# Two graph layers in single-precision pairs: y formed as [channel, node] without transposes, softmax sums from rows, x1 + mix summed in PSUM

### Which function is being tuned?

```python
# x [32, 256, 512] (batch, channel, node), adj [256, 256], N = 512 nodes
h = relu(layernorm(x))                               # over the last axis
q, k = wq @ h, wk @ h                                # per batch, [512] each
att = softmax(leaky_relu(q[None, :] + k[:, None]))   # [512, 512], rows m, sums over n
y = einsum('cn,mn->cm', h, att)
x1 = x + relu(adj @ y + bm[:, None])
h = relu(layernorm(x1))                              # [256, 512]
z_l, z_g, v = h @ W_lang.T, h @ W_grav.T, h @ W_V.T
A_l = relu(cosine(z_l, z_l)) * not_eye
A_g = exp(-dist2(z_g, z_g) / (2 * sigma**2)) * not_eye
K = w * rows_to_one(A_l * adj) + (1 - w) * rows_to_one(A_g * adj)
out = x1 + (K @ v) @ W_O.T
```

### What was edited?

y is formed with the channels on the partitions: the stationary operand is a part of (adj @ h)^T, and the weights of the 512 nodes are the moving one. The two columns of ones are no longer read there, except for batch 0. The sums come from VectorE instead: for each of four groups of 128 rows of the softmax, one instruction over 512 columns with an accumulated output. The inverse sums go to DRAM and come back on all partitions as a row, by which VectorE scales y, in place of ScalarE. ScalarE copies x1 into the PSUM banks of the mix, the mix is added onto it, and ScalarE copies the sum out; before, VectorE added x1 to the mix. The relu and bias of the distances and the scaling of K_g go from VectorE to ScalarE. Several subtractions of 512 columns become one of 1024 or 2048. The work on h of a batch goes one turn ahead (b+3), x has five buffers instead of four, and the order of a turn is new on every engine. The core of the diff:

```diff
-            def weighted(c, tiles):
+            def weighted(c):
...
-                        nc.tensor.matmul(dst, pw_hi[:, j, ms], gt_hi[:, j, :], start=(j == 0), stop=False)
-                        nc.tensor.matmul(dst, pw_hi[:, j, ms], gt_lo[:, j, :], start=False, stop=False)
-                        last = nc.tensor.matmul(dst, pw_lo[:, j, ms], gt_hi[:, j, :], start=False, stop=(j == FT - 1))
+                for r in range(RT):
+                    rs = slice(r * P, (r + 1) * P)
+                    dst = bank[Y_BANK[r]][:, :]
...
+                        nc.tensor.matmul(dst, gt_hi[:, j, rs], pw_hi[:, j, :], start=(j == 0), stop=False)
+                        nc.tensor.matmul(dst, gt_hi[:, j, rs], pw_lo[:, j, :], start=False, stop=False)
+                        last = nc.tensor.matmul(dst, gt_lo[:, j, rs], pw_hi[:, j, :], start=False, stop=(j == FT - 1))
+                    last.then_inc(s.y_done, 1)
...
+            def turn(b, adj):                        # TensorE
+                a, c, e = after(b, 2), after(b, 1), after(b, -1)
+                project_both(b)
+                pe.wait_ge(s.gt_lo_done, FT * (c.n + 1))
+                if b.n > 1:
+                    pe.wait_ge(s.added, RT * e.n)
+                weighted(c)
+                pe.wait_ge(s.tg_lo_done, 2 * (b.n + 1))
+                if adj:
+                    adj_h(a, (0, 1))
+                pe.wait_ge(s.tl_lo_done, 2 * (b.n + 1))
+                if adj:
+                    adj_h(a, (2, 3))
+                pe.wait_ge(s.al_done, b.n)
+                pe.wait_ge(s.dist_done, b.n)
                 half_gram(b, 0)
-                transpose_y(c)
                 half_gram(b, 1)
+                if adj:
+                    pe.wait_ge(s.gt_lo_done, FT * a.n + 2)
+                values(b, 0)
+                transpose_k(e)
                 turn_over(b)
+                if adj:
+                    pe.wait_ge(s.gt_lo_done, FT * (a.n + 1))
                 transpose_h2(c)
+                pe.wait_ge(s.kt_lo_done, b.n)
+                pe.wait_ge(s.x1_in_out, RT * b.n)
+                mix(e, 0)
+                mix(e, 1)
                 values(b, 1)
...
+            def x1_into_out(b):                      # ScalarE
+                act.wait_ge(s.x1_done, RT * (b.n + 1))
+                act.wait_ge(s.y_scaled, RT * (b.n + 2))
+                for r in range(RT):
+                    nc.scalar.copy(bank[OUT_BANK[r]][:, :], xt[b.x][:, r, :]).then_inc(s.x1_in_out, 1)
+
+            def copy_out(b, r):
+                act.wait_ge(s.stored, 1 + 16 * b.n)
+                act.wait_ge(s.out_done, RT * b.n + r + 1)
+                nc.scalar.copy(result[:, r, :], bank[OUT_BANK[r]][:, :]).then_inc(s.added, 1)
...
+            def sum_p(c, first, end):                # VectorE
...
+                    nc.vector.scalar_tensor_tensor(
+                        out=p_of_row[:, t % 2, :], in0=a_row, scalar=r_col[:, t:t + 1],
+                        in1=b_row, op0=ALU.mult, op1=ALU.max, accum_out=den_col[:, t:t + 1]).then_inc(s.den_done, 1)
+                if end == FT:
+                    dve.wait_ge(s.den_done, FT * c.n)
+                    nc.vector.reciprocal(rinv_col[:, :], den_col[:, :]).then_inc(s.rinv_done, 1)
...
+            def scale_y(c, r):
+                dve.wait_ge(s.y_done, RT * c.n + r + 1)
+                nc.vector.tensor_tensor(ys[:, r, :].rearrange("p (r c) -> p r c", c=C), in_two(Y_BANK[r]), rinv_row,
+                                        ALU.mult).then_inc(s.y_scaled, 1)
...
+            def turn(b, adj, norm0):                 # VectorE
+                c, a, d, e = after(b, 1), after(b, 2), after(b, 3), after(b, -1)
+                if b.n > 1:
+                    low_v(e, 1)
+                sum_p(c, 2, FT)
+                low_p(c, 0, 2)
+                low_p(c, 2, FT)
+                low_t(b, 0, s.tl_hi_done, banks23, s.tl_lo_done)
+                low_t(b, 1, s.tg_hi_done, banks01, s.tg_lo_done)
+                kernels(e)
+                masked_l(e)
+                row_scales(e)
+                dve.wait_ge(s.rinv_in, 16 * c.n)
+                scale_y(c, 0)
+                masked_g(e)
+                row_coefs(e)
+                scale_y(c, 1)
+                residual(c, 0)
+                residual(c, 1)
                 statistics2(c)
...
+                combine(e)
...
+                low_kt(e)
                 norms_of(b)
...
                 low_h2t(c)
+                if adj:
+                    rows_of(a)
+                if norm0:
+                    low_h(d)
+                if adj:
+                    weights_p(a, 0, FT)
                 low_v(b, 0)
+                if adj:
+                    sum_p(a, 0, 2)
```

More of the change, by code:

```diff
@@ L91, in graph_layers_kernel @@
         gate_inv = sb("gate_inv", [P, 2])
-        xt = [sb(f"xt{k}", [P, RT, N]) for k in range(4)]
+        xt = [sb(f"xt{k}", [P, RT, N]) for k in range(5)]
         stats = sb("stats", [P, 2, RT, 6])
@@ L148, in ps @@
             return ctx.enter_context(nc.psum_tensor(name, shape, f32))
[L150 to L153, removed]
+        banks01, banks23, banks47, gram = (ps(n, [P, 2, 512]) for n in ("banks01", "banks23", "banks47", "gram"))
+        bank = [t[:, i, :] for t, i in ((banks01, 0), (banks01, 1), (banks23, 0), (banks23, 1), (banks47, 0),
+                                        (gram, 0), (gram, 1), (banks47, 1))]
         U_BANK = [[2, 3, 5, 6], [1, 0, 4, 7]]
@@ L165, in graph_layers_kernel @@
         LAST_OUT_BANK = [5, 4]
[L166 to L170, removed]
+        GT_PAIRS, FIRST_GT_PAIRS, GT1_PAIRS = [banks01, banks23], [banks47, banks01], [banks01, gram]
+        KT_BANK, OUT_BANK = 1, [4, 7]
+        END_KT_BANK, END_OUT_BANK = 2, [3, 2]
+        Q_ROW_BANK, K_ROW_BANK = 4, 7
+        qk_scratch = nc.dram_tensor("qk_scratch", [1, 2 * N + P], f32)
+        q_part, k_part, top_part = slice(0, N), slice(N, 2 * N), slice(2 * N, 2 * N + P)
+        rinv_scratch = nc.dram_tensor("rinv_scratch", [P, FT], f32)
         norm_scratch = nc.dram_tensor("norm_scratch", [P, 2 * RT], f32)
@@ L287, in _ @@
             load_x(batch(2))
[L289 to L292, removed]
+            load_x(batch(3))
+            def turn(b, adj):
+                c, a, e = after(b, 1), after(b, 2), after(b, -1)
+                write_rinv(c)
+                read_rinv(c)
+                if b.n > 1:
+                    store(after(e, -1))
+                if b.n > 1 and b.n + 3 < B:
+                    load_x(after(b, 3))
+                if adj:
+                    write_qk(a)
+                    read_qk(a)
                 write_norms(b)
-                if norm0:
-                    read_k(a)
                 read_norms(b)
[L297 to L300, removed]
             sp.wait_ge(s.wv_lo_done, FT)
[L303 to L308, removed]
+            load_x(batch(4))
+            write_qk(batch(1))
+            read_qk(batch(1))
+            for n in range(B - 1):
+                turn(batch(n), n + 2 < B)
+            store(batch(B - 3))
             store(batch(B - 2))
@@ L313, in _, with product @@
             sp.wait_ge(s.stored, 1 + 16 * (B - 1 + RT))
[L315 to L320, removed]
         @block.tensor
         def _(pe):
-            def product(dst, pairs, starts=True, ends=True):
+            def product(dst, pairs, starts=True, ends=True, onto=False):
                 last = None
                 for n, (lh, ll, rh, rl) in enumerate(pairs):
-                    nc.tensor.matmul(dst, lh, rh, start=(starts and n == 0), stop=False)
-                    nc.tensor.matmul(dst, lh, rl, start=False, stop=False)
-                    last = nc.tensor.matmul(dst, ll, rh, start=False, stop=(ends and n == len(pairs) - 1))
+                    nc.tensor.matmul(dst, lh, rh, start=(starts and n == 0), stop=False, skip_group_check=onto)
+                    nc.tensor.matmul(dst, lh, rl, start=False, stop=False, skip_group_check=onto)
+                    last = nc.tensor.matmul(dst, ll, rh, start=False, stop=(ends and n == len(pairs) - 1),
+                                            skip_group_check=onto)
                 return last
@@ L370, in transpose_h2 @@
                             d = 2 * half + t
-                            last = nc.tensor.transpose(bank[H2T_BANK[half]][:, t * C + r * P:t * C + (r + 1) * P],
+                            last = nc.tensor.transpose(bank[banks[half]][:, t * C + r * P:t * C + (r + 1) * P],
                                                        h2[:, r, d * P:(d + 1) * P], ident[:, :])
@@ L426, in mix, with mix_at_end @@
                 product(bank[OUT_BANK[r]][:, :],
+                        [(kt_hi[:, m, rs], kt_lo[:, m, rs], v_hi[m][:, :], v_lo[m][:, :])
+                         for m in range(RT)], False, onto=True).then_inc(s.out_done, 1)
+            def mix_at_end(b, r):
+                rs = slice(r * P, (r + 1) * P)
+                product(bank[END_OUT_BANK[r]][:, :],
```

(258 more changed lines are left out.)

419 lines of the change are left out of this document (178 added, 241 removed).

### What does the profiler show before the change?

The page is one execution under the profiler, slowest core; times in us unless marked ns, Lnnn a source line. Parts: engine busy times, 40 slices in busy tenths (PEclk is TensorE's granted clock), DMA queues, the critical chain, the costliest instruction groups (busy, mean ns, idle before and its releaser), DMA issues. The chain is left out here.

```text
span 1090.8 us, 19301 instructions
## 1 busy us (share of the span) xinstructions
PE 1080.7 (99%) x7167; PEld 981.3 (90%) x7167; DVE 871.6 (80%) x2639; ACT 616.1 (56%) x1183; POOL 80.2 (7%) x139
## 2 busy tenths in 40 slices
PE   8999999999999999999999999999999999999998
PEld 6989999999999999999999999999999999999986
DVE  6768887778887778887778887778887778887765
ACT  5556565655655656655656655556655555655541
POOL 1000000000000000000000000000000000000000
PEclk9999999999999999999999999999999999999999
DMA  6110122220122220112221121220121221022101
GB/s 231 33 23 9 53 61 62 61 62 14 49 61 62 62 61 15 48 61 62 61 61 19 44 61 62 61 62 18 44 62 62 61 61 29 33 62 61 42 30 40
DMA packets 38700, 57.95 MB, mean 53 GB/s; under 512 B 11728, under 2 KB 12240, under 8 KB 38608
## 3 DMA queue, kind: packets, MB, share of 16 engines
q1 hardware_dynamic: 38608, 56.72, 18.1%
HBM read 39.78 MB, written 16.92 MB: 52 GB/s over the span
## 5 line engine op out<-in xcount | busy, mean ns | idle before, releaser
L351 PE MATMUL bank<-gt_hi,pw_hi 128*128 128x258 f32 x512 | 145.4, 284 | 1.9 <-DVE pw_lo L860 1.9
L353 PE MATMUL bank<-gt_hi,pw_lo 128*128 128x258 f32 x512 | 144.7, 283 | 0.0
L352 PE MATMUL bank<-gt_lo,pw_hi 128*128 128x258 f32 x512 | 144.5, 282 | 0.0
L860 DVE TENSOR_TENSOR v_lo<-bank,v_hi 128x512 fp32r<-128x512 f32 x64 | 44.1, 690 | 88.3 <-ACT v_hi L668 88.3
L668 ACT CAST v_hi<-bank 128x512 fp32r<-128x512 f32 x64 | 37.5, 587 | 135.0 <-PE bank L330 135.0
L860 DVE TENSOR_TENSOR t_lo<-bank,t_hi 128x512 fp32r<-128x512 f32 x128 | 85.2, 686 | 32.3 <-ACT t_hi L668 32.2
L328 PE MATMUL bank<-m_hi,h2t_hi 128*128 128x512 f32 x256 | 104.3, 407 | 0.0
L812 POOL TENSOR_TENSOR rstd<-var_eps,minus_half 128x2 f32<-128x2 f32 x64 | 49.1, 768 | 736.1 <-DVE var_eps L873 736.1
L328 PE MATMUL gram<-t_hi,h2t_hi 128*128 128x512 f32 x256 | 102.5, 400 | 0.0
L330 PE MATMUL bank<-m_hi,h2t_lo 128*128 128x512 f32 x256 | 101.1, 395 | 0.0
L329 PE MATMUL bank<-m_lo,h2t_hi 128*128 128x512 f32 x256 | 100.9, 394 | 0.0
(11 more groups left out here) (200 smaller groups left out, 3073.2 us busy)
## 6 DMA issues: line engine op xcount, KB each, us to landing
xt<-in_x SPq DMA_DIRECT2D x32, 512.0 KB, 6.5
out_x<-result SPq DMA_DIRECT2D x31, 512.0 KB, 5.7
k_rows<-k_scratch SPq DMA_DIRECT2D x31, 320.0 KB, 3.7
stage_b<-norm_scratch SPq DMA_DIRECT2D x31, 256.0 KB, 4.7
stage_a<-in_wl SPq DMA_DIRECT2D x4, 256.0 KB, 4.8
stage_b<-in_wg SPq DMA_DIRECT2D x1, 1024.0 KB, 8.5
yn<-in_wo_t SPq DMA_DIRECT2D x2, 256.0 KB, 7.9
xt<-in_wv SPq DMA_DIRECT2D x1, 512.0 KB, 9.1
```

Of the source, the lines that this page charges most:

```text
L351: nc.tensor.matmul(dst, pw_hi[:, j, ms], gt_hi[:, j, :], start=(j == 0), stop=False)
L352: nc.tensor.matmul(dst, pw_hi[:, j, ms], gt_lo[:, j, :], start=False, stop=False)
L353: last = nc.tensor.matmul(dst, pw_lo[:, j, ms], gt_hi[:, j, :], start=False, stop=(j == FT - 1))
L860: nc.vector.tensor_tensor(dst, src, f(hi), ALU.subtract).then_inc(done, 1)
```

### What were the times without the change?

| | before |
|---|---|
| device time, median of 3 | 1091.76 us (1091.3 to 1091.87) |
| profiled execution, its own time | 1092.56 us |
| span of the profile | 1090.8 us |
| granted TensorE clock, mean | 0.998 |
| TensorE busy / VectorE / ScalarE / GpSimd | 1080.7 / 871.6 / 616.1 / 80.2 us |
| DMA queue 1 | 18.1% of 16 engines' span |

### What did the forecast say?

TensorE's matmuls set the time if other engines keep up: 1.17 us saved a turn, 31 turns, 36 us, gives 1055 us; adding 0.1 us a turn at K and 2 us for the first turn gives 1060 us, range 1051 to 1078.

### What happened to the run time?

The kernel now needs 13.7% more time.

The kernel became slower: 1242.19 us against 1091.82 us (medians of four), a ratio of 1.1373 (95% interval 1.1359 to 1.1386).

What follows compares the result with a forecast made beforehand.

Steps and rivals of the forecast that it cites:

- the trip of the inverse softmax sums through DRAM: Row sums' DRAM round trip: 2 us allowed for the first turn, where it is not hidden; a possible wait each turn.
- the transposed K: From K's transposes to the mix on TensorE: ScalarE's copy and VectorE's 0.69 us subtraction must pass; 0.1 us a turn allowed.
- VectorE's load: VectorE, with 20% to spare before, gains row sums and scalings, gives up other work; expected not to exceed 90% busy.
- The slower case: Waits each turn at the row sums' DRAM trip, kt or crowded VectorE exceed 1.17 us saved; 1.6 gives about 1105; chance 0.12.
- The weighted sum in 24 products: On TensorE, 48 products of 258 columns (5.76 us) become 24 of 512 columns: 5.54 us, 0.22 less.
- the eight transposes: Transposes of y removed from TensorE per batch: 0.79 us, with some 0.08 us from the first product behind them.
- 1.17: Microseconds of TensorE work saved a turn, from the transposes of y, the weighted sum and the new order; 36 us in 31 turns.
- the 3.1 us allowed for a wait at K: Allowance of 0.1 us a turn for TensorE waiting between the transposes of K and the mix.
- 1.6 us of other work: Two groups of eight transposes on TensorE between K's transposes and the mix, where there had been 2.31 us of other work.

### Why was the prediction wrong?

**The main cause** is one small DMA that the prediction passed over. The change sends each partition's largest q to DRAM in a write of its own, 128 pieces of four bytes side by side, where before it rode along as the last of 20 bytes per partition. That write takes 7.9 us to land, the old one 1.4 us, and the read that brings the rows to all partitions waits for it. With the write left out the kernel took 1064.11 us instead of 1242.19; with it put back alone, its bytes read by nobody, 1214.88 us; and with it put into the kernel before, that one took 1277.07 us instead of 1092.96. With 16-byte pieces, or 4-byte pieces 64 bytes apart, the same second write landed in 2.5 and 2.3 us, and the kernel took 1064.05 and 1065.89 us.

**What the delay costs.** A turn lasted 37.44 us with the write and 31.65 us without it, 5.79 us more. TensorE's wait for v_lo (the low part of v) is 108.7 us over 30 turns, 3.6 us of it. The other 2.2 us lie in the 30 products behind the wait, which run mostly at 1.2 GHz, the lower of the two levels of TensorE's clock: over 29 turns they took 5.96 us by the mean (4.97 to 6.40), 0.20 us of it a second wait, against 3.60 us in a turn of the kernel without the write. So the lost clock adds more than half again to the wait. Of the 178 us between the two kernels 151 come with the write alone, its bytes unread; the other 27 go with the read behind it, which landed in 5.1 us where the read of 512 KB took 3.8, and why it did is open.

**Why 512 bytes on a queue stop TensorE.** The lateness is not felt by whom the data is for: the rows serve the weighted sum of the next turn. But the new order puts the instructions that read the rows ahead of the handling of v on both VectorE and ScalarE, and each engine goes through its program in order. In one turn of the trace VectorE stood idle for 6.09 us and ScalarE for 5.77 us while the first half of v lay in PSUM, and TensorE's next product, at 621.48, needed the bank that v lay in; it began as VectorE's v_lo (620.74, 0.68 us) ended. The old order is hardly safer: there VectorE takes the row's maximum ahead of the second half of v_lo. With the quick write it waited 0.9 us for the row in the whole run, with the slow one 219.2 us.

**The step that failed.** The prediction took the time to be TensorE's work alone, "as long as the other engines keep up". It checked this by busy shares and by a list of places where a turn could wait: the trip of the inverse softmax sums through DRAM, the transposed K, and VectorE's load. The path of q and k through DRAM stands in none of its terms, and so was put at nothing, though the change rewrote it; it cost 5.79 us a turn. The trace before (3.7 us for the read, 1.4 us for the write) could not price a write of another shape, but the new write should have been on the list. The slower case, 1.6 us of waiting a turn and 1105 us, was too mild: the wait was 3.6 us, and the fall of the clock behind it was not thought of.

**What was right.** TensorE alone set the time before, and the sum of its work was nearly right: without that write the kernel came to 1064.11 us where 1060 was forecast. The weighted sum in 24 products took 5.57 us (5.54 forecast), and the eight transposes are gone. The turn became 0.95 us shorter (32.60 less 31.65), not 1.17; of the 0.22 us between them 0.16 is the two projections, each taking 3.60 us where it took 3.52 before, with the same products. Why they start 0.120 rather than 0.117 us apart was not tried. That the sum came within 4 us is in part luck: the smaller saving adds 6.8 us in 31 turns, and the 3.1 us allowed for a wait at K were not needed.

**Fears that did not come true.** Between the transposes of K and the mix that reads the result, the prediction counted 1.6 us of other work and feared a wait. Without the write there are 1.67 us, and TensorE does not wait. Without the write VectorE is busy for 84% and ScalarE for 71%, and neither holds TensorE up.

**Size alone does not tell.** The small writes compared here have pieces of 4, 16 or 20 bytes, and only 4-byte pieces side by side were slow (medians of 7.8 to 8.1 us to land, against 1.4 to 2.5). The Trainium skill, "DMA: Bandwidth & Descriptors", section "Specifications", sets 512 B as the least transfer for line rate and says that SDMA does a read-modify-write below it. No run here shows the read-modify-write, and as all of these pieces are below 512 B, that rule alone does not tell them apart.

### What carries over to other kernels?

When a change rewrites a small transfer, list it with its piece size and layout and look at what waits for its landing, however few its bytes: a write of 512 bytes in 4-byte pieces side by side cost 151 us here when nobody read its bytes (1214.88 less 1064.11), and 178 us as the change has it (1242.19 less 1064.11). Send a scalar per partition along with other data of that partition, in one piece of 16 or 20 bytes, or do without it (one reduction over 512 elements in place of 128 took 0.68 us, not 0.29). In a program run in order, an instruction that waits for DRAM should stand behind the work that the busiest engine needs next; this follows from the chain above, and no run tried it.

### What did the hardware show that was not expected?

- A write to DRAM of 128 pieces of 4 bytes, side by side, landed in 7.0 to 10.1 us in three kernels; the same pieces 64 bytes apart in 1.4 to 3.3 us, and 16-byte pieces side by side in 1.4 to 3.2 us. So small pieces alone are not slow, nor are neighbours alone; why both together are, no run shows.
- TensorE's granted clock was 1.00, and after 2.99 us without work it was 0.55 over the next 7 us. In the kernel with the slow write put back alone, one turn had two waits, of 1.14 and 0.61 us, and behind them products of 256 columns started 0.21 to 0.22 us apart for 3.2 us. Here a stall was paid for twice, once as the wait and once as slow products.
- A broadcast read of 512 KB to 128 partitions landed in 3.7 to 3.9 us by the median, and one of 320 KB in 3.7 us. The two reads that fetched the bytes of the slow write took longer, 5.1 us each, one of 576 KB and one of 320 KB. No run tells whether that is due to those bytes or to other transfers at the time.
